# First attention: transposes straight behind each head's scores, then the projection and the value products

**Profile.** How to read it: one execution, slowest core, us unless ns; L and a number is a source line. 1 busy time by engine, 2 the same in 40 slices (tenths; PEclk the granted TensorE clock), 3 DMA queues, 4 the chain that set the end, 5 groups by cost and what they waited for, 6 DMA issues and landing times. The chain is left out here.

```text
span 1758.9 us, 36739 instructions
## 1 busy us (share of the span) xinstructions
PE 1485.0 (84%) x11896; PEld 1129.9 (64%) x11896; DVE 1070.8 (61%) x2084; ACT 886.3 (50%) x1922; POOL 721.0 (41%) x432
## 2 busy tenths in 40 slices
PE   4799999999999999999999999999558702857780
PEld 2577777777777777777777777777446402645550
DVE  5466676666766656666666666676559307458613
ACT  2466666666666666666666666666313201212210
POOL 2543344433445334453334543344221753122474
PEclk8799999999999999999999999999858856976755
DMA  6110000000000000000000000000160333012136
GB/s 233 52 34 17 16 16 16 22 27 16 16 16 16 33 16 16 16 16 33 16 16 16 16 33 16 16 16 16 25 169 12 59 49 81 1 44 60 45 37 152
DMA packets 73988, 67.28 MB, mean 38 GB/s; under 512 B 13536, under 2 KB 64736, under 8 KB 73696
## 3 DMA queue, kind: packets, MB, share of 16 engines
q1 hardware_dynamic: 64736, 58.96, 11.0%
q0 software_dynamic: 9216, 7.87, 3.2%
HBM read 29.85 MB, written 20.19 MB: 28 GB/s over the span
## 5 line engine op out<-in xcount | busy, mean ns | idle before, releaser
L613 ACT ACTIVATE probs<-S,negmax 128x640 f32<-128x640 f32 (+7 forms) x512 | 379.7, 742 | 348.0 <-DVE negmax L700 332.8
L700 DVE TENSOR_REDUCE negmax<-S 128x1 f32<-128x640 f32 (+7 forms) x512 | 386.2, 754 | 261.1 <-PE S L459 256.2
L752 POOL TENSOR_TENSOR KL<-KT,KH 64x1024 fp32r<-64x1024 f32 x132 | 324.4, 2457 | 107.6 <-ACT KH L572 92.4
L476 PE MATMUL TP<-ident,probs 128*128 128x128 f32 x2320 | 355.2, 280 | 9.1 <-ACT PT L589 8.4
L476 PEld LDWEIGHTS TP<-ident,probs 128*128 128x128 f32 x2320 | 256.6, 141 | 159.0 <-issue 144.7
L489 PE MATMUL O<-PT,V 128*64 128x128 f32 x4668 | 313.1, 279 | 0.0
L456 PE MATMUL S<-KH,Q 128*128 128x512 f32 (+3 forms) x768 | 302.0, 393 | 10.6 <-POOL KL L752 10.6
L745 POOL TENSOR_TENSOR Q<-QT,Q 64x1024 fp32r<-64x1024 f32 x66 | 156.6, 2373 | 360.2 <-ACT Q L572 338.1
L677 DVE COPY PT<-TP 128x512 f32<-128x512 f32 (+3 forms) x386 | 203.3, 555 | 152.2 <-PE TP L476 148.7
L489 PEld LDWEIGHTS O<-PT,V 128*64 128x64 f32 x4668 | 250.9, 137 | 20.5 <-issue 5.6
L456 PE MATMUL S<-KL,Q 128*128 128x512 f32 (+3 forms) x768 | 255.6, 345 | 0.0
(11 more groups left out here) (178 smaller groups left out, 1734.2 us busy)
## 6 DMA issues: line engine op xcount, KB each, us to landing
xb<-XT SPq DMA_DIRECT2D x32, 512.0 KB, 3.2
zbuf<-zero_tile SPq DMA_DIRECT2D x16, 528.0 KB, 5.2
z_f<-zbuf SPq DMA_DIRECT2D x16, 512.0 KB, 7.3
wqk<-wqk_in SPq DMA_DIRECT2D x32, 128.0 KB, 2.0
table<-xn_f SPq DMA_DIRECT2D x8, 512.0 KB, 4.0
wu<-wu_in SPq DMA_DIRECT2D x33, 64.0 KB, 2.7
X<-x_in SPq DMA_DIRECT2D x4, 512.0 KB, 5.8
keyrow_f<-keyrow_in SPq DMA_DIRECT2D x4, 512.0 KB, 6.0
```

The lines of the kernel that those rows point to most:

```text
L476: last = nc.tensor.transpose(TP[n % 2][:, (k - a) * P:(k - a + 1) * P], probs[:, h, pi % 2, k * P:(k + 1) * P], ident[:, :])
L613: nc.scalar.activation(probs[:, h, i % 2, 0:w], S[h][:, 0:w], ACT.Exp, bias=negmax[:, i % 2, h:h + 1], accum_out=rowsum[:, u, i, h:h + 1]) ...
L700: nc.vector.tensor_reduce(out=negmax[:, i % 2, h:h + 1], in_=S[h][:, 0:(i + 1) * P], op=ALU.max, axis=AX.X, negate=True).then_inc(max_read ...
L752: nc.gpsimd.tensor_tensor(KL[rows, par, h, :], KT[OWN[h], :], KH[OWN[h], par, h, :].bitcast(F32), ALU.subtract).then_inc(k_split, 1)
```

**Timings so far.**

- median of 3 runs: 1758.48 us (1756.81 to 1760.06)
- the profiled execution, its own time: 1760.68 us
- its span in the profile: 1758.9 us
- mean granted TensorE clock: 0.898 of full speed
- TensorE matmul busy: 1485.0 us (84%)
- TensorE weight load busy: 1129.9 us (64%)
- VectorE busy: 1070.8 us (61%)
- ScalarE busy: 886.3 us (50%)
- GpSimd busy: 721.0 us (41%)

**Reference program.**

```python
q = (x @ w_q).reshape(bs, n, h, hd)
k = (x @ w_k).reshape(bs, n, h, hd)
v = (x @ w_v).reshape(bs, n, h, hd)
scale = 1.0 / jnp.sqrt(jnp.asarray(hd, dtype=x.dtype))
q = q * scale
k = k * scale
dot = jnp.einsum('bqhd,bkhd->bhqk', q, k)
causal = jnp.tril(jnp.ones((n, n), dtype=bool))
dot = jnp.where(causal, dot, jnp.asarray(-jnp.inf, dtype=dot.dtype))
att = jax.nn.softmax(dot, axis=-1)
out = jnp.einsum('bhqk,bkhd->bqhd', att, v).reshape(bs, n, h * hd)
return out @ w_u + b_u
```

**Change tried.** Inside a step, each head's `turn` (the transposes) is placed directly behind that head's `scores`. The projection `pair_fill` comes behind the first head's transposes, the value products `sum_values` behind the second head's. In step 2 both halves of `turn_rinv` stand behind the second head's scores. The waits inside `scores`, `turn` and `sum_values` are as they were, and the other engines' programs too.

```diff
                     for i in range(BT):
                         scores(j, u, i, 0)
+                        turn(j, u, i, 0)
                         kind, half, _ = FILLS[i]
                         if i == 0:
                             pe.wait_ge(pair_loaded[1 - u], 32 * (j + 1) if u == 0 else 32 * (j + 2))
...
                         pair_fill(kind, half, 1 - u, n)
-                        if i == 2:
-                            turn_rinv(2 * j + u, 0)
-                        turn(j, u, i, 0)
                         scores(j, u, i, 1)
                         if i == 2:
-                            turn_rinv(2 * j + u, 1)
+                            for half in range(2):
+                                turn_rinv(2 * j + u, half)
+                        turn(j, u, i, 1)
                         sum_values(j, u, i)
-                        turn(j, u, i, 1)
```

**After the run.**

| | before | after |
|---|---|---|
| median | 1758.82 us (4 runs, 1756.81 to 1760.06) | 1820.38 us (4 runs, 1818.28 to 1822.51) |
| span of the profiled execution | 1758.9 us | 1818.0 us |
| mean granted TensorE clock | 0.898 | 0.912 |

A forecast was written before the change was run, and what follows sets the result against it. TensorE was taken to bound the stage: 2.4 us of new waits a pair less 0.2 us already waited, 2.2 us times 32 pairs, gave 70 us, shaded to 62 us. Forecast: 1820 us, between 1780 and 1855; slower: 0.84.

The forecast's parts named there:

- TensorE bounds the stage: Attention stage: TensorE is full, 198.82 us of 200 between 500 and 700 us, so nothing gives new waits back.
- the chain maximum, exponential, copy: After the second head's scores: VectorE's maximum, ScalarE's exponential, then the copy; 3.44 us into step 0, 3.24 us into step 5.
- The new waits, step by step: First head's transposes, without the projection's cover: 0.9 + 0.6 + 0.4 + 0.4 + 0.1 = 2.4 us a pair.
- The waits that were there already: TensorE's existing waits for ScalarE's copies of transposed probabilities: 0.2 us a pair (7.1 us over 27 pairs), subtracted from 2.4.
- shaded its 70 us to 62 us: Whole stage: loss of 70 us lowered to 62 us, as the second head's earlier transposes let ScalarE copy at once.
- The way to the other side: VectorE gets the first head's transposes 1.1 us sooner, chains shorten below TensorE's cover: 1752 us; faster by over 0.2%: 0.10.
- The rival, that the order of matmuls costs by itself: Set up for the experiments: TensorE loses the time between its own matmuls, as one kind follows another; no chance given.

**Why the prediction held, and where its sum was off.**

The change makes the kernel 61.6 us slower (1758.8 to 1820.4 us, ratio 1.0351 with an interval of 1.0333 to 1.0369). The main cause is a wait on TensorE: the first head's transposes of a step may start only when ScalarE has copied the second head's transposes of the step before, and the projection, which used to stand in front of those transposes and fill that time, now comes behind them. That is shown from both sides. With one ScalarE copy fewer to wait for, and nothing else changed, the time fell from 1820.4 to 1771.2 us. With ScalarE's copies placed ahead of its exponential and TensorE's order kept, it fell to 1733.3 us.

**TensorE bounds the stage, so a new wait there is paid in full.** This held. TensorE's busy time in a 200 us stretch fell from 198.82 to 191.22 us, and nothing gave the time back later. The 32 pairs of heads that the stage works through took 1.97 us more each, 63 us.

**What delays the copies is the chain maximum, exponential, copy.** This held, and is shown: with the copies taken out of that chain, by their order on ScalarE alone, the wait was gone (idle time before the transposes 0.4 us, after 55.8 us).

**The new waits, step by step.** A pair of heads is worked through in 8 steps, 0 to 7. The prediction set 0.9 us for the entry of the next pair's step 0, 0.4 for step 4, 0.6 for step 5, 0.4 for step 6 and 0.1 for step 7, 2.4 us a pair. The kernel with the copies ahead of the exponential has the same TensorE program without the wait, so it measures them. From the first head's scores to its transposes the kernel after took 1.35, 1.21, 1.40, 1.34 and 1.33 us in steps 0, 4, 5, 6 and 7, and that kernel 0.34, 0.81, 0.87, 0.99 and 1.10 us (medians). The differences are 1.01, 0.40, 0.53, 0.35 and 0.23 us; with 0.06 in step 3 the sum is 2.58 us. For step 5 the prediction had found 1.17 us without the projection and estimated that half would stay; that was good (0.53 us). The reason given, that an addition of VectorE's would no longer delay the maximum, held too: the maximum came 0.43 us after the end of the second head's scores instead of 1.01 us, and from the end of those scores to the end of the copy it was 2.65 us instead of 3.24 us.

**The waits that were there already: the step that was off.** The prediction subtracted 0.2 us a pair for them, as "7.1 us over 27 pairs". The 27 is the number of waits in the list, between 300 and 1300 us and not over the whole stage: 26 of about 0.23 us, one in each pair, and a single one of 1.1 us at the end of the stage. By the starts of instructions the old waits were about 0.7 us a pair. From the projection to the transposes the kernel before took 1.307 us in step 5, where steps 1 to 4 took 0.914 us with projections of the same size, and 1.06 us in step 0; in step 6, with the value projection, it took 1.12 us against 0.95 us in step 7. That makes 0.39 + 0.15 + 0.17 = 0.71 us. In just these three steps the transposes began 0.14 us after the last of ScalarE's copies had ended, as they did in all the waiting steps of the kernel after; in the other steps of the kernel before it was 0.30 us or more. Steps 5, 0 and 6 are also where the kernel with the copies ahead of the exponential beat the kernel before, by 0.42, 0.17 and 0.19 us. The recorded idle time is too small, since the matmul ahead of a wait is drawn with a modelled end that covers the first part of it. In one step 5 the projection began at 706.82 us, so without a wait the transposes would have begun at 707.73 us. The projection is drawn until 707.90 us, and the transposes began at 708.13 us. The Trainium skill (Perfetto Trace Analysis, "Summary: the profiler window per engine type") says that for TensorE the profiler's end is an estimate; this trace agrees, with 0.23 us recorded there where starts show about 0.39 us.

**Why 1820 us came out all the same.** The new waits were larger than the sum had them (2.58 against 2.4 us), the old ones much larger (0.7 against 0.2 us), which leaves 1.9 us a pair. The prediction had 2.2 us and shaded its 70 us to 62 us for another reason, that the second head's earlier transposes let ScalarE copy at once. That reason has some truth: with the second head's transposes left behind the value products the kernel took 1861.5 us, 41 us more. But it was no measure of the 8 us. Part of the agreement is luck.

**The way to the other side.** The prediction allowed that VectorE's earlier work might shorten all chains below TensorE's cover, at 1752 us. Some did get shorter: from the end of the second head's scores to the end of the copies it was about 0.6 us less into steps 5 and 6 (3.23 to 2.60 us and 3.48 to 2.87 us, medians). It was not enough, since the projection's 0.9 to 1.1 us of cover was gone. The chain into step 0, the costliest, did not shorten at all (3.44 and 3.53 us).

**The rival, that the order of matmuls costs by itself,** is ruled out as the main cause. The kernel with the new order on TensorE throughout ran in 1733.3 us, faster than the one before. Steps 1 and 2 took the same before and after (3.80 and 3.60 us against 3.80 and 3.59 us). A few hundredths of a microsecond per step, seen when the projection alone was put back ahead of the first head's transposes, stay open.

The kernel with the projection put back was also a miss of its own. It took 1782.2 us where 1735 to 1760 us had been expected if the lost cover were the whole story. ScalarE's copies were covered again but for 0.25 us a pair, but in step 0 the second head's transposes, now right behind its scores, had to wait for VectorE's copies of the first head's: step 0 took 0.56 us more than before. In the measured change the projection stands between the two heads' transposes and covers that.

**What to carry to other kernels.**

When a piece of independent work is moved on the engine that bounds a stage, ask which wait it was covering, and compare the starts of what follows with the end of the chain on the other engines: here, from step 7 to the next pair's step 0, 2.52 us of cover against a chain of 3.44 us gave 0.9 us of wait, and 1.01 us was measured. Before giving up the order, look at the waited engine's own order: ScalarE's copies stood behind an exponential that they didn't need, and putting them first made the loss of 61.6 us into a gain of 25.5 us over the kernel before. A wait for all copies of a step, where the bank to be written needs one fewer, cost 49 us in the changed order.

**What the runs showed that was not expected.**

- The list of waits understated TensorE's standing by more than half: one wait of about 0.23 us in each pair (7.1 us in 27 waits, of which one of 1.1 us at the end of the stage) where starts of instructions, and the kernel without the wait, show about 0.7 us. A page that calls TensorE busy for 198.82 us of 200 still left room: the same matmuls took 36.93 us a pair before and 36.16 us with the waits gone, 2% less.
- The Trainium skill (Perfetto Trace Analysis, "Matmuls") advises that independent matmul groups rotate through different PSUM banks, so that the emptying of one overlaps the next. These transposes rotate through two banks. The runs show that in the changed order a part of this overlap was lost to a wait for the copies out of both banks: 1820.4 us with it, 1771.2 us with the wait for the needed bank alone. Where ScalarE's copies ended early enough, the wait for both held nothing up: 0.4 us of idle time in all before the transposes, at 1733.3 us.
- ScalarE, busy for 62% of the stage in the kernel after (123.69 us of 200), had room to copy in the time in which it waited for the maximum. The exponential started 1.39 us after the start of its maximum instead of 1.26 us, though two copies of 0.98 us in sum had been put ahead of it.
